# Triple products on four 64 x 64 arrays of TensorE, and eight fields instead of six picked by one-hot matmul

**Trace summary.** One profiled execution on the slowest core, in us unless ns is written; L12 is line 12 of the kernel. 1 busy time (PEld: TensorE's weight loads), 2 busy tenths in 40 slices (PEclk: granted clock), 3 DMA queues, 4 the chain that ended last, 5 costly groups with the idle time before them and its releaser, 6 DMA issues.

```text
span 532.0 us, 16818 instructions
## 1 busy us (share of the span) xinstructions
PE 492.4 (93%) x6753; PEld 459.2 (86%) x6753; DVE 322.5 (61%) x1451; ACT 358.8 (67%) x889; POOL 320.2 (60%) x327
## 2 busy tenths in 40 slices
PE   2873977997999999999999999999999999999998
PEld 2553967787999999999999999999999999999987
DVE  5499479367766757575757575757585857554000
ACT  3663644754686868586868686777777786868642
POOL 6787887777777777777777777777777400000000
PEclk9985555697999999999999999999999999999999
DMA  8520000231011111101010101111111100000000
GB/s 269 159 55 13 12 12 12 64 82 34 15 20 31 20 33 18 35 17 35 16 36 15 37 15 32 21 22 28 22 31 19 29 6 5 8 3 6 4 6 3
DMA packets 29745, 17.29 MB, mean 33 GB/s; under 512 B 20278, under 2 KB 28646, under 8 KB 29667
## 3 DMA queue, kind: packets, MB, share of 16 engines
q1 hardware_dynamic: 18994, 9.77, 7.0%
q0 software_dynamic: 10240, 5.26, 6.5%
q10 hardware_dynamic: 432, 1.18, 0.7%
HBM read 14.77 MB, written 0.03 MB: 28 GB/s over the span
## 4 chain that ended last, share of the span: by engine, by line
PE 87%; DVE 4%; DMA 4%; ACT 3%; issue 1%; SPq 0%; DVEq 0%
PE ps_t L823 41%; PE ps_z L850 21%; PE ps_s L836 8%; PE ps L885 6%; DMA tt<-in_hot 4%; PE ps L875 3%; PE ps L876 3%; ACT bd L625 2%; PE ps L892 1%; PE ps_z L860 1%; PE ps L873 1%; DVE tt L430 1%; DVE hot_table L427 1%; PE ps_z L858 1%; DVE one_hot L506 1%
## 5 line engine op out<-in xcount | busy, mean ns | idle before, releaser
L374 POOL DMA_INDIRECT gathered<-in_tbl,idx_all x320 | 319.4, 998 | 99.7 <-issue 96.9
L625 ACT ACTIVATE tt<-ps_t 32x96 f32<-32x96 f32 (+4 forms) x588 | 231.9, 394 | 113.8 <-PE ps_t L823 103.5
L823 PE MATMUL ps_t<-bd,prod 64*109 64x54 f32 (+1 forms) x4096 | 223.7, 265 | 20.9 <-issue 12.1
L823 PEld LDWEIGHTS ps_t<-bd,prod 64*109 64x109 f32 (+1 forms) x4096 | 210.3, 179 | 34.5 <-issue 24.6
L850 PE MATMUL ps_z<-tt,cw 128*128 128x128 f32 x928 | 121.8, 281 | 0.7 <-ACT late L698 0.7
L850 PEld LDWEIGHTS ps_z<-tt,cw 128*128 128x128 f32 x928 | 109.5, 192 | 3.7 <-issue 1.1
L556 DVE TENSOR_TENSOR prod<-et,ps_e 128x16 f32<-128x16 f32 (+3 forms) x832 | 94.5, 193 | 0.0
L562 DVE TENSOR_TENSOR prod<-et,ps_e 128x256 f32<-128x256 f32 (+2 forms) x192 | 81.7, 480 | 1.1
L515 DVE TENSOR_REDUCE gathered<-ps_s 128x96 f32<-128x288 f32 x32 | 14.6, 457 | 102.6 <-PE ps_s L836 102.6
L625 ACT ACTIVATE bd<-et 32x864 f32<-32x864 f32 x64 | 60.2, 940 | 13.1 <-DVE et L527 11.7
L506 DVE TENSOR_SCALAR one_hot<-ids_b,row_no 125x768 bf16<-125x768 f16 x160 | 53.4, 406 | 0.0
(11 more groups left out here) (122 smaller groups left out, 236.4 us busy)
## 6 DMA issues: line engine op xcount, KB each, us to landing
gathered<-in_tbl,idx_all POOLq DMA_INDIRECT x320
ids_b<-hot_ids SPq DMA_DIRECT2D x16, 187.5 KB
late<-tt SPq DMA_DIRECT2D x144, 6.5 KB
w2t<-in_w2t SPq DMA_DIRECT2D x2, 832.0 KB, 16.6
late<-in_wt ACTq DMA_DIRECT2D x2, 512.0 KB
tt<-in_hot SPq DMA_DIRECT2D x1, 937.5 KB
gathered<-in_wa SPq DMA_DIRECT2D x1, 840.0 KB, 6.7
tt<-in_wb SPq DMA_DIRECT2D x1, 840.0 KB, 8.8
```

Source lines behind the costliest of these rows:

```text
L374: pool.indirect_dma_start(out=gathered[:, b, f * DIM:(f + 1) * DIM], out_offset=None, in_=tables[f], in_offset=bass.IndirectOffsetOnAxis(a ...
L625: return nc.scalar.activation(dst, src, ACT.Copy)
L823: last = nc.tensor.matmul(ps_t[n][0:ROWS[n], u * SIDE:(u + 1) * SIDE, j * COLS:(j + 1) * COLS], prod[h][rows, r - h * HR, BASE[n]:BASE[n] ...
```

**Timings so far.**

- median of 3 runs: 533.48 us (532.18 to 535.03)
- the profiled execution's own time, and its span: 533.82 us, 532.0 us
- busy: PE, PEld (weight load), ACT, POOL, DVE: 492.4, 459.2, 358.8, 320.2, 322.5 us
- chain that ended last, by engine: PE 87%, DVE 4%, DMA 4%, ACT 3%
- chain, by line: PE L823 (triples) 41%, PE L850 (second layer) 21%, PE L836 (picks) 8%, DMA of the hot tables 4%, their splitting on DVE (L427, L430) 1% each
- GpSimd L374, the gathers: 320 of 998 ns
- TensorE's granted clock: 0.50 of full speed from 40 to 80 us, 0.73 from 80 to 120, 0.87 from 120 to 146, 1.00 after that

**Reference program.**

```python
e  = jnp.stack([tbl_f[ids[:, f]] for f in range(26)], axis=1)      # (2048, 26, 32)
x1 = einsum('bik,bjk,hij->bhk', e,  e, W1) + b1[None, :, None]     # (2048, 128, 32)
x2 = einsum('bik,bjk,hij->bhk', x1, e, W2) + b2[None, :, None]
z  = concatenate([x1, x2], axis=1).sum(-1)                         # (2048, 256)
h  = relu(concatenate([z, dense_ctx], axis=1) @ W_top1 + b_top1)
h  = relu(h @ W_top2 + b_top2)
y  = h @ W_top3                                                    # (2048, 1)
```

**Modification.** Two more fields (16 and 17, 1250 rows each) join the hot ones: 18 fields are gathered, and eight are picked, four in each of two rounds. Every triple product is split by output rows: the first 64 rows and the rest (45, or 33 instead of 32 by one column of zeros) are matmuls of their own, so that each uses an array of 64 rows and 64 columns.

```diff
-HOT = [20, 23, 24, 25, 2, 10]
+HOT = [16, 17, 20, 23, 24, 25, 2, 10]
-HOT_CHUNKS_OF = [10, 10, 10, 10, 8, 8]
-ROUNDS = [range(0, 3), range(3, 6)]
+HOT_CHUNKS_OF = [10, 10, 10, 10, 10, 10, 8, 8]
+ROUNDS = [range(0, 4), range(4, 8)]
...
-PAIRS = ROWS[0] + ROWS[1]
+PAIRS = ROWS[0] + ROWS[1] + 1
+LAST_ROW = [ROWS[0], ROWS[1] + 1]
...
 SIDE = QUADS // 2
+ARRAY = P // SIDE
...
-                    last = nc.vector.memset(prod[h][:, :, at:at + 1], 1.0)
+                    nc.vector.memset(prod[h][:, :, at:at + 1], 1.0)
+                last = nc.vector.memset(prod[h][:, :, PAIRS - 1:PAIRS], 0.0)
...
-                    for u in range(QUADS // SIDE):
-                        rows = slice(u * SIDE * DIM, (u + 1) * SIDE * DIM)
-                        last = nc.tensor.matmul(
-                            ps_t[n][0:ROWS[n], u * SIDE:(u + 1) * SIDE, j * COLS:(j + 1) * COLS],
-                            prod[h][rows, r - h * HR, BASE[n]:BASE[n] + ROWS[n]],
-                            bd[p][rows, r, :, :], start=True, stop=True)
+                    for first, end in ((0, ARRAY), (ARRAY, LAST_ROW[n])):
+                        for u in range(QUADS // SIDE):
+                            rows = slice(u * ARRAY, (u + 1) * ARRAY)
+                            last = nc.tensor.matmul(
+                                ps_t[n][first:end, u * SIDE:(u + 1) * SIDE, j * COLS:(j + 1) * COLS],
+                                prod[h][rows, r - h * HR, BASE[n] + first:BASE[n] + end],
+                                bd[p][rows, r, :, :], start=True, stop=True)
```

**Predicted.** TensorE was taken to set the end from about 146 us. Triples (some 28 us steady, about 8 throttled), picks (17) and tables (5 to 8) add 58 to 61 us, some absorbed by start waits: 575 us, range 490 to 598.

**Outcome.** Run time went down by 4.7%.

| | before | after |
|---|---|---|
| median | 534.03 us (532.18 to 535.03, 4 runs) | 508.43 us (507.80 to 509.08, 4 runs) |
| ratio to before, 95% interval | | 0.9525 [0.9494, 0.9555] |
| span of the profiled execution | 532.0 us | 507.3 us |
| TensorE records | 6753 | 11169 |
| GpSimd, gathers | 320 | 288 |

The account below looks back on a forecast made before the run.

Parts of the forecast that it names:

- What sets the triples' time: In TensorE's triples: weight loads cost most, some 90 ns for 109 columns, about 52 for 64; streaming bounds 45 or 33.
- The order of the passes: In TensorE's triples: passes start in program order, the next product waits; 32 products take about 1.85 us per group.
- The sum that the prediction added up: Added time of triples, picks and the hot tables' load and splitting over the whole kernel: 58 to 61 us.
- waits in the start: At the kernel's start: existing waits absorb some of the 58 to 61 us added; no separate size given.
- The rival it named: TensorE's four arrays load and stream independently: group about 1.0 us, kernel near 495 us; chance of faster 0.41.
- The picks: On TensorE: matmuls per tile go from 56 to 76, 17 us; hot tables' load and splitting at the start, 5 to 8.
- Two gathers fewer buy nothing until TensorE is faster: On GpSimd: it works ahead of TensorE, gathers ending near 420 us, so two fewer per tile gain nothing yet.
- Close to what 18 gathers allow: In the independent-arrays rival: the kernel's end near 495 us lies close to the limit set by GpSimd's 18 gathers.

**Why the prediction was wrong.**

The measured outcome, 508.43 us after 534.03, has one main cause: the four arrays load and stream at the same time, without waiting for each other's second pass, so that a group of triples takes 1.07 us instead of 1.67 and 1.50. With the four arrays alone, without the added picks, the kernel took 491.85 us. With the same matmuls put on two arrays it took 577.45 us, and a group 1.83 us.

**What sets the triples' time: right.** The prediction said that the weight loads do. A load record of 64 columns takes 134 ns, of 109 columns 172, of 96 columns 162 and of one column 82, so a pass needs 52, 90 or 80 ns of load. The streaming of the 54 columns bounds it from below; long fp32 matmuls at the start of the kernel before show its rate (timeline, at a granted clock of 1.00):

```profile
23.27 0.76 PE L808 MATMUL ps_e<-gathered,w2t 128*128 128x356 f32 x2
23.87 0.76 PE L808 MATMUL ps_s<-gathered,w2t 128*128 128x356 f32 x2
```

Two passes of 356 columns take 0.60 us, 0.84 ns per column, so 54 columns take about 45 ns per pass, an estimate from these rows.

**The order of the passes: the step that failed.** The prediction held that passes start in program order and that the next product therefore waits for both passes of the one before, 45 to 52 ns of waiting and some overhead for each of 32 products, 1.85 us per group. Measured is 1.07 us, 33 ns per product, less than a single stream of 54 columns. In 1.07 us there are 64 streams of 45 ns, 2.88 us, so 2.7 run at once on average. The single records of tile 14 after show it (start us, length ns, columns of the array; matmuls only, from the trace's own table of records):

```
442.634 209 33
442.641 209 33
442.642 218 64
442.648 218 64
442.686 205 33
442.693 205 33
442.700 218 64
442.706 218 64
442.733 213 33
442.739 212 33
442.758 218 64
442.764 218 64
```

The records come in pairs, one for each half of the rows. The two arrays with 64 columns start a pass every 58 ns, the two with 33 columns every 47 to 52 ns, though in the program their products alternate. Before, two arrays with 109 columns started theirs every 96 ns. The Trainium skill ("TensorEngine Tiling (Array Packing)", Tiling Modes, Key Properties) says that the tiles operate independently and can load weights and multiply in parallel; the trace agrees, with 2.7 streams at a time. In this trace the independence has a limit: from 442.83 us on, when the arrays with 33 columns are two passes (one product) ahead, their starts lie 70, 47, 68, 48 and 69 ns apart, on average at the pace of the others.

So a pass takes about the longer of its array's load and its stream, plus some 6 ns, and a group the sum of the passes of its busiest array, plus some 0.13 us at its ends, where the shape changes (two groups in a row take 2.00 us, one alone 1.07). That is 16 x 96 ns before (109 columns), 16 x 58 ns after. It also gives 1.86 us for the same matmuls on two arrays, 16 passes of 58 ns and 16 of 50 on each (measured 1.83), and 0.93 us with 48 columns, where the stream takes over (measured 0.92). Exchanging the order of the four products left the kernel at 507.47 us. The rows that the prediction read could not refute the wrong step: with two arrays both readings give 96 ns per product. The single records of the kernel before could have: at the head of a group (same columns as above)

```
307.202 296 109
307.209 297 109
307.338 256 109
307.345 256 109
```

two products start 7 ns apart, before the second pass of either; in all 91 groups from 146 to 460 us the first two starts lie within 15 ns. The next product did not wait for the second pass of the one before.

The sum that the prediction added up, 58 to 61 us, would have given 591 to 595 us; the forecast of 575 took 17 to 20 us off for waits in the start without working them out.

**The rival it named: nearly right.** The prediction's strongest way to the other side was independent arrays, about 1.0 us per group, 4 us saved and 1 us paid for the picks per tile, 495 us. Group, saving and price per tile came as said, and where nothing disturbs it a tile takes 24.69 us instead of 27.77. The average from tile 2 to tile 14 is 26.51, since TensorE stalls inside groups of triples while GpSimd gathers and SyncE copies rows of `tt`. With the gathers of the later tiles left out a tile took 24.7 us, the profiled span fell from 507.3 to 486.7 us and the median from 508.43 to 491.15 us (two runs). These 17 to 21 us the rival lacked. It was given 0.41 where the order of passes, an assumption that no row showed, was given 0.55.

**The picks: right.** The forecast was 17 us on TensorE and 5 to 8 in the start, less some waits. Alone, on two arrays, they made the kernel 3.76% slower (553.87 us after 532.03): 0.85 us per tile, and in tile 2 the picks start 8.3 us later, after a load and splitting of the tables that took 6.2 us longer. Taken out of the combined kernel they gave back 16.6 us.

**"Two gathers fewer buy nothing until TensorE is faster": right, and more.** They buy nothing with the faster TensorE either. With 20 gathers per tile GpSimd still ran 5 to 16 us ahead, and the kernel was faster, not slower. "Close to what 18 gathers allow" named a limit that is not there: after the change the last gathers end at 391.9 us, 58 us before VectorE takes their rows. With 20 gathers the limit is near, though: they take GpSimd about 25.1 us per tile, and the kernel took 25.84. The combined change is a gain of 40 us (four arrays alone) with a cost of 17 us inside it.

**What to carry to other kernels.**

Where small fp32 matmuls on part of TensorE's rows are bound by their weight loads, splitting the output columns so that the arrays stand in both column halves shortens the busiest array's load, even with twice as many matmuls: count the passes of the busiest array, each at the longer of load and stream, and not the passes of all. When a row can be read as either "independent" or "in order", look at the single records at the head of a group, where the first starts of two arrays tell the two apart. Look also at which engine comes next: here ScalarE held about half of the chain of an undisturbed tile after the change, and a still shorter group (0.92 us with 48 columns) bought nothing. A change that moves work onto the engine that sets the end, to relieve one that runs ahead of it, should be timed by itself: here it took away 16.6 us of a 40 us gain.

**What had not been expected of the hardware.**

TensorE stalled for up to 0.4 us at a time with nothing to wait for, in stretches where it issues a pass about every 17 ns while GpSimd's gathers run and SyncE copies rows of `tt`; before the change, with both, there was none of this from 146 us on. One such stretch was followed by a lower clock: windows of the kernel after (busy time and instructions of each engine, granted clock, DMA share, GB/s).

```profile
173.00:200.00 27.00, 26.44 (x696) 24.17 (x696) 19.45 (x87) 20.99 (x52) 20.72 (x21) 1.00 0.18 29
200.00:227.00 27.00, 25.75 (x553) 23.58 (x552) 15.56 (x66) 16.68 (x40) 20.48 (x21) 0.87 0.18 29
227.00:254.00 27.00, 26.55 (x708) 24.19 (x710) 19.83 (x88) 21.65 (x53) 20.71 (x21) 1.00 0.18 29
```

Between 205 and 209 us TensorE issued one group of triples in broken pieces, the granted clock was 0.50 from 208.0 to 214.8 us (1.2 of 2.4 GHz), and that tile took 30.9 us. After the change the stalls come almost only where gathers and copies run together: nearly all groups beside the copies take 1.07 us when the gathers are left out, and so do those away from the copies while the gathers run. How the two hold TensorE up, by their descriptors, their data or the fetching of its instructions, stays open.
